# A graph-attention edge loop: one more TensorE product of constant columns per item

## The diff under test

Ahead of the two products of an item's sums, TensorE multiplies the identity by 248 columns of the constant matrix `bm` and writes them to columns 264 to 511 of the item's PSUM bank. Nothing reads these columns. The wait for the bank (`added`) moves ahead of the new product; the waits for the weighted rows (`msg_ok`) and the one-hot matrices (`hot_ok`) stay between the new product and the sums.

```diff
                         if m % NI == 0:
                             pe.wait_ge(exp_ok, i * 2 + (at // NI + 1))
+                        after(pe, added, k1 - 2)
+                        pe.matmul(ps_acc[m % 2][:, PW:512], ident[:, :], bm[:, :, :].rearrange("p t d -> p (t d)")[:, 0:512 - PW], start=True, stop=True)
                         pe.wait_ge(msg_ok, k1)
                         pe.wait_ge(hot_ok, i * (2 * QUADS) + (at // QI + 1))
-
-                        after(pe, added, k1 - 2)
                         for j in range(G):
```

## What the kernel has to compute

```
x = x + gnn(layernorm(x))
gnn:  feat_src = (feat @ W_n).reshape(N, 8, 32)
      el, er   = einsum('nhd,hdt->nht', feat_src, attn_l / attn_r)
      em       = einsum('ef,hft->eht', edge_attr_16, attn_m)
      e  = leaky_relu(sum_t((el[src] + er[dst] + em) * edge_attr_4) / 3, 0.2)
      a  = softmax of e over the edges of one destination
      out[dst] += feat_src[src] * a
x = x + moe(layernorm(x))        # 8 experts, top 2
```

## The kernel as it stood

| | us |
|---|---|
| median of 3 runs | 3924.86 |
| the profiled execution | 3912.7 |
| its span | 3911.1 |
| TensorE busy (span) | 2896.5 (74%) |
| GpSimd busy | 1860.7 (48%) |
| VectorE busy | 1999.0 (51%) |
| ScalarE busy | 1601.9 (41%) |

### Its profile

The page is one execution under the profiler, slowest core; times in us unless marked ns, Lnnn a source line. Parts: engine busy times, 40 slices in busy tenths (PEclk is TensorE's granted clock), DMA queues, the critical chain, the costliest instruction groups (busy, mean ns, idle before and its releaser), DMA issues. The chain is left out here.

```text
span 3911.1 us, 67638 instructions
## 1 busy us (share of the span) xinstructions
PE 2896.5 (74%) x12540; PEld 2232.1 (57%) x12541; DVE 1999.0 (51%) x4985; ACT 1601.9 (41%) x3638; POOL 1860.7 (48%) x2066
## 2 busy tenths in 40 slices
PE   2553778888888888888888888742099999999910
PEld 1232666766676666666666666642067777777700
DVE  5731567667767766767666777664111111111122
ACT  2321556655656556565565655511022222222200
POOL 0002777777777777777777777303600000000056
PEclk9775688778878788777787888755599999999955
DMA  7856656566656665656656656633320001000044
GB/s 210 289 190 214 193 164 174 163 180 164 167 164 164 172 165 161 172 160 172 168 160 169 165 164 158 66 131 157 106 81 31 32 30 32 31 31 31 27 123 144
DMA packets 337209, 535.21 MB, mean 137 GB/s; under 512 B 167849, under 2 KB 255967, under 8 KB 327370
## 3 DMA queue, kind: packets, MB, share of 16 engines
q0 software_dynamic: 97776, 309.23, 29.6%
q1 hardware_dynamic: 214238, 202.11, 16.4%
q10 hardware_dynamic: 25036, 22.45, 1.8%
HBM read 432.74 MB, written 100.82 MB: 136 GB/s over the span
## 5 line engine op out<-in xcount | busy, mean ns | idle before, releaser
L857 POOL DMA_INDIRECT rows<-table,idx x1664 | 1575.9, 947 | 567.5 <-issue 444.5
L900 PE MATMUL ps_acc<-rows,hot 128*128 128x264 f32 x3328 | 1154.9, 480 | 94.1 <-DVE acc L1195 68.7
L900 PEld LDWEIGHTS ps_acc<-rows,hot 128*128 128x128 f32 x3328 | 707.3, 235 | 203.1 <-issue 83.6
L885 PEld LDWEIGHTS ps_term<-er,hot_t 128*128 128x128 f32 x3328 | 579.7, 233 | 262.5 <-issue 221.7
L885 PE MATMUL ps_term<-er,hot_t 128*128 x3328 | 570.8, 301 | 133.0 <-ACT hot_t L981 72.3
L1195 DVE TENSOR_TENSOR acc<-acc,ps_acc 128x264 f32 x832 | 356.7, 429 | 525.6 <-PE ps_acc L900 389.8
L1181 DVE TENSOR_TENSOR rows<-rows,ps_p 128x512 f32<-128x512 f32 x832 | 565.8, 680 | 3.4 <-ACT ps_p L1003 0.5
L992 ACT ACTIVATE hot<-iota_row,neg_rel 128x128 f32<-128x128 f32 x1664 | 546.3, 388 | 22.0 <-PE ps_acc L900 18.3
L1659 PE MATMUL ps_h<-w,acc 128*128 x1680 | 528.4, 457 | 0.6 <-ACT acc L1590 0.6
L1582 POOL DMA_DIRECT2D slots_y<-acc x105 | 56.7, 540 | 852.8 <-ACT acc L1599 852.8
L1659 PEld LDWEIGHTS ps_h<-w,acc 128*128 128x128 f32 x1680 | 302.5, 190 | 158.8 <-issue 36.5
(11 more groups left out here) (251 smaller groups left out, 3035.6 us busy)
## 6 DMA issues: line engine op xcount, KB each, us to landing
dst_row<-rel_d SPq DMA_DIRECT2D x52, 1024.0 KB
rows<-table,idx POOLq DMA_INDIRECT x1664
rec<-rec_d SPq DMA_DIRECT2D x848, 24.0 KB
rec_d<-acc SPq DMA_DIRECT2D x16, 1050.0 KB
slots_x<-zero_row ACTq DMA_DIRECT2D x24, 640.0 KB, 4.6
acc<-slots_x SPq DMA_DIRECT2D x105, 128.0 KB, 2.0
slots_y<-acc POOLq DMA_DIRECT2D x105, 128.0 KB, 2.0
acc<-in_edge_attr_dram SPq DMA_DIRECT2D x16, 700.0 KB
```

What stands on the lines that cost most here:

```text
L857: pool.indirect_dma_start(rows[w][:, t, :], None, table, bass.IndirectOffsetOnAxis(ap=idx[w][:, t:t + 1], axis=0)).then_inc(gathered[w * Q ...
L885: last = pe.matmul(ps_term[s % 2][:, t * HT:(t + 1) * HT], hot_t[s % 2][:, t, :], flat(er[:, ds(b, 1), :]), start=False, stop=(t == QT - 1))
L900: last = pe.matmul(ps_acc[m % 2][:, 0:PW], hot[m // QI % 2][:, m % QI * G + j, :], rows[m // NI][:, tile_of(m % NI, j), 0:PW], start=(j == ...
```

## Measured

The kernel now needs 0.87% more time.

The kernel with the change takes 3960.19 us (median of 9 runs, 3939.92 to 3962.91), against 3922.34 us before (10 runs): a ratio of 1.0087, 95% interval 1.0072 to 1.0102. The profiled execution took 3950.9 us, its span is 3949.3 us. It is slower by 0.9%; faster by about 1% was forecast.

A forecast was written before the change was run, and what follows sets the result against it. The prediction took GpSimd and TensorE to share the edge loop's pace, with the clock deciding. It set some 40 us net gain against 3922.34 us, without itemising the terms, and forecast 3885 us, range 3830 to 4100.

The forecast's parts named there:

- GpSimd's gathers limit the gain: Edge loop: GpSimd's gathers waited only about 123 us for others, so relieving TensorE could save at most some 120 us.
- the clock would mostly stay up: TensorE in the edge loop: shorter waits and more columns likelier keep the clock up from its mean of 0.79.
- the 7.0 us of a batch's products would fit into TensorE's idle time of 6.8 us: TensorE, per batch of 16: at full clock the new work just fits; at today's clock 2 to 5 us spill over.
- some 40 us net: Whole kernel: the likeliest gain, some 40 us, capped by GpSimd's floor; faster was given 0.54.
- The way to the slower side: TensorE: clock still falls every batch, products cost 0.98 us at half speed, spill about 4 us per batch; slower 0.38.

## Looking back

### Why the prediction was wrong

The main cause: GpSimd's gathers set the pace of the edge loop, each waits for a buffer that the sums of an item (256 edges) free, and the new products made those sums late. Beyond the usual pause of 0.30 us between two gathers, GpSimd waited 65.8 us in the kernel after the change and 29.7 us before; these 36.1 us are nearly all of the 38 us by which the medians differ (3922.34 and 3960.19 us). A new product costs TensorE about 0.455 us at full clock, 7.3 us for a batch of 16 items, and many of the 16 stand where TensorE is already busy or where the next step waits for it. What they bring is worth less: the time at half clock fell from 16.6 to 5.8 us per batch, which by halves gives back 5.4 us, and 1.2 us went into waits. The batch grew from 40.94 to 41.60 us.

The same bargain with the products put where TensorE waits wins: eight per batch, five ahead of the wait for the scores and three ahead of that for the one-hot matrix, made 3889.12 us, a ratio of 0.9909, and left 0.1 us of waiting to the gathers.

Point by point:

- That GpSimd's gathers limit the gain was right, but the limit was read too wide. With the products in the waits a batch took 40.06 us, and 32 gathers at 1.251 us from one to the next make 40.0 us. The 123 us for which the gathers were said to wait for others hold the usual pauses of 0.30 us, put down to TensorE, and 31 us before the first gather; 29.7 us were left to save, less than the 40 us that were forecast.
- That the clock would mostly stay up was right. Its mean from 1400 to 2000 us rose from 0.79 to 0.95, and the half-clock stretches of the edge loop went from 84 to 36.
- That the 7.0 us of a batch's products would fit into TensorE's idle time of 6.8 us was wrong, and this is the step that failed. The idle time was read as room; it fell by only 1.24 us of 6.97. It lies in waits for other engines, the scores above all (still 2.1 to 2.5 us long after the change), while at 1530 to 1532 us of the trace after the change the products are in a stretch without a gap. Idle time in one place does not pay for work in another if each item's work is in a fixed order.
- The sum behind "some 40 us net" was never made. From the prediction's own numbers the clock could give back at most half of 40% of 40.9 us, 8.2 us, if it never fell at all; 7.0 us of work was to be set against it. So even a clock that stays up left a narrow margin, and at 5.4 us given back there was none. Half is itself too much where another engine sets the pace: from the transpose of the scores to the third small product behind it a batch took 10.28 us at half clock before, and 9.35 us at full clock after the change, with TensorE waiting for VectorE.
- The way to the slower side was right that work would spill over, and wrong in its condition and its size: it took the clock to fall in every batch as before, and the spill to be about 4 us per batch, near 4100 us. The clock rose, and the batch still grew, by 0.66 us. Even with two products per item the kernel took only 4030.49 us, with the clock at 1.00 throughout 1400 to 2000 us.

What shows that place and not the clock decides: two kernels with eight products per batch won back almost the same clock (8.72 and 9.08 us left at half). With the eight ahead of the sums in the stretch around the scores (from the transpose of a batch's scores to the score products behind TensorE's wait for the one-hot matrix), the kernel took 3934.61 us, no gain (ratio 1.0014, 0.9997 to 1.0031), and the gathers waited 51.0 us. With the eight in the waits it took 3889.12 us, and they waited 0.1 us.

The rival that the wait for the PSUM bank, moved ahead, did the harm fell. With that wait back in its place and the products in another bank ahead of the score products, the kernel took 3991.01 us, slower still. With the wait moved and two products in place of one, it took 4030.49 us: the length counts.

The rival that the clock is worth nothing in the stretch around the scores is not refuted for the stretch itself: with the products in the waits, the stretch took 21.52 us instead of 21.69, with 5.0 us less of it at half clock. The gain lay behind it, in the rest of the batch (18.54 us instead of 19.25).

The Trainium skill ("TensorE: Matmul & The Clock Gate", Part 1, "HAM oscillation") reckons the loss of a half-clock stretch as half its length. The traces agree for the product itself, 0.97 us at half clock and 0.50 us at full; for the part of a batch behind the transpose of the scores they do not, 10.28 us at half clock and 9.35 us at full.

Why the products in the stretch around the scores lengthened it, from 21.69 to 22.40 us, although its time at half clock fell from 14.1 to 7.8 us, shows in the traces: three of them stand ahead of the small products that VectorE's next steps need, and where the clock was at half, the third of these came 12.77 us behind the transpose instead of 10.28 us. In the kernel before, TensorE idled at most 0.01 us ahead of any of the three on average, so it set the pace there.

Two things stay open. Why the products ahead of the score products cost more than those ahead of the sums is not shown. And the count by batch rests on one trace of each kernel and on 47 batches; over all 51 intervals from one transpose of scores to the next the means are 40.96 us before, 41.67 us after and 40.36 us with the products in the waits, so the gain of the last is smaller than the 47 batches say. Its "rest" also holds short gaps that the trace does not list as idle.

### What to carry to other kernels

Before adding work to keep TensorE's clock up, set its time against the most that the clock can give back, half of the time now spent at half clock (less where another engine then sets the pace), and ask of each place whether TensorE waits there. In this kernel 8 products in waits gained 0.9%, and 16 spread over all items lost 0.9%. An idle share is no budget: read from the timeline which wait it sits in, and put the work ahead of that very wait. And before a wait in a profile is taken for time to be saved, compare it with the pause that lies between any two of the same instructions: here 0.30 us, and most of the gathers' 123 us were such pauses and the start.

### What was not expected of the hardware

With 496 added columns per item the granted clock was 1.00 throughout 1400 to 2000 us, with TensorE busy for 551.23 of 600 us; with 248 it was 0.95 at 514.55 us and without them 0.79 at 500.60 us. In the kernel after the change the clock fell behind one wait for the scores of 2.45 us (0.50 from 1506 to 1509 us) and stayed at 1.00 behind the next, of 2.11 us (1545 to 1548 us). And the stretch around the scores of a batch (from their transpose to the score products behind the wait for the one-hot matrix) took 21.57 us with two products per item at full clock and 21.69 us with none, 14.1 us of it at half clock: at full clock it carried 14 more products in the same time.
